# FFN up products from high and low float32r parts over 128 + 64 features, ranks in another PSUM bank, attention's output transposed in its own stage

## The edit

- The up products: the weights are scaled by the norm weight and split once, on GpSimd, in a high float32r part and the rest. The transposed normed rows are split in the same way, the high part by ScalarE, the rest by VectorE. Features are taken as 128 + 64. The 64 last ones are transposed twice, so that partitions 0 to 63 hold their high part and 64 to 127 their rest. Five float32r products of 274 columns take the place of two float32 products of 273.
- VectorE makes the two subtractions between the reductions of the head norm. Hidden step 2 takes ScalarE's SiLU itself and no longer tanh with a second VectorE operation. Hidden step 1 comes earlier.
- The ranks use bank 5, and the third chunk of queries and keys bank 2.
- Attention's output is transposed in the same period in which it is made, behind the second up step; its sum of squares and root move with it.

```diff
-            w(mem.w12[:, :, 0, :], I["attn_w1"].rearrange("(k p) n -> p k n", k=2))
-            w(mem.w12[:, :, 1, :], I["attn_w2"].rearrange("(k p) n -> p k n", k=2))
+            for j, n in enumerate(("attn_w1", "attn_w2")):
+                w(w12[:, 0, j, :], I[n][0:128, :])
+                for half in range(2):
+                    w(w12[half * 64:half * 64 + 64, 1, j, :], I[n][128:D, :])
...
-                    scale(w12[:, k, j, :], lnw[:, 2, k:k + 1])
+                    scale(w12[:, k, j, :], mem.lnf[:, k:k + 1])
+                    step(PO.tensor_copy(mem.w12s[0][:, k, j, :], w12[:, k, j, :]), 1)
+                    step(PO.tensor_tensor(mem.w12s[1][:, k, j, :], w12[:, k, j, :], mem.w12s[0][:, k, j, :].bitcast(f32),
+                                          ALU.subtract), 1)
...
-    SC, QK, REST, FB, QT = (0, 1, 4, 5), (7, 4, 5), (0, 1, 6), (4, 0, 6, 4), (0, 6, 0)
+    LE = L + 1
+    SC, QK, REST, FB, QT = (0, 1, 4, 5), (7, 5, 2), (0, 1, 6), (4, 0, 6, 4), (0, 6, 0)
...
+        xs, xl = sb("x2_t_hi", [128, 2, LE], f32r), sb("x2_t_lo", [128, LE], f32r)
...
@@ VectorE @@
                         V.tensor_reduce(ss[:, q * H2:(q + 1) * H2], qb[:, q * NQK:(q + 1) * NQK].rearrange("p (h d) -> p h d", d=DH),
                                         AX.X, ALU.add).then_inc(front_step, 1)
+                        if k and q < 2:
+                            k.x2_rest(q)
...
                     self.rotated(0)
+                    if k:
+                        k.hidden(1)
                     self.times_cos(2)
                     self.cos_plus_sin(1)
                     self.rotated(1)
-                    if k:
-                        k.hidden(1)
...
+                def x2_rest(self, k):
+                    if k == 0:
+                        self.wait(x2_a)
+                        V.tensor_tensor(xl[:, 0:L], bank[3][:, 0:L], xs[:, 0, 0:L].bitcast(f32), ALU.subtract).then_inc(x2_lo, 1)
+                    else:
+                        tail = xs[64:128, 1, 0:L]
+                        V.tensor_tensor(tail, bank[4][64:128, 0:L], tail.bitcast(f32), ALU.subtract).then_inc(x2_lo, 1)
...
                 if t:
                     t.logits_in()
-                if o:
-                    o.destinations()
...
                     f.features(0)
                     if b:
-                        b.half_silu(2)
+                        b.hidden(2)
                     f.features(1)
-                    if b:
-                        b.hidden_of_half(2)
                     f.features(2)
...
@@ ScalarE @@
-                def copy_t(self, ready, done, k):
-                    self.wait(ready)
-                    A(xb[:, :, :], two(k, L), ACT.Copy).then_inc(done, 1)
+                def copy_t(self):
+                    self.wait(at_t)
+                    A(xb[:, :, :], two(2, L), ACT.Copy).then_inc(at_a, 1)
+
+                def x2_hi(self):
+                    self.wait(x2_t)
+                    A(xs[:, :, 0:L], mem.psum[:, 3:5, 0:L], ACT.Copy).then_inc(x2_a, 1)
 
                 def silu(self, m):
                     self.wait(f_mm, m, 4)
-                    if m < 2:
+                    if m < 3:
                         A(th[:, m, :], bank[FB[m]][:, 0:L], ACT.Silu).then_inc(f_silu, 1)
...
-                if b:
-                    b.sumsq(0, att[:, b.lane], att_done, att_ss)
-                    b.copy_t(at_t, at_a, 2)
...
                     f.rest(0, 1, 2)
-                if b:
-                    for m in range(2):
-                        b.silu(m)
-                if f:
-                    f.features(0)
-                if b:
+                if a:
+                    Back(a_).sumsq(0, att[:, a_.lane], att_done, att_ss)
+                if b:
+                    b.silu(0)
+                if a:
+                    Back(a_).copy_t()
+                if b:
+                    b.silu(1)
                     b.silu(2)
                 if f:
-                    f.features(1, 2)
+                    f.features(0, 1, 2)
...
@@ TensorE @@
-                def qk(self, b):
+                def qk(self, o):
                     self.wait(lat_done)
                     for q in range(NCH):
-                        if b and q == 1:
-                            b.wait(x2_a)
+                        if o and q == 1:
+                            o.wait(rk_read)
...
                 def norm2_t(self):
                     self.wait(xn2_done)
-                    transpose_rows(xn2, x2_t, 4)
+                    for q in range(NCH):
+                        TR(bank[3][:, q * CH:(q + 1) * CH], xn2[:, q, 0:128], ident)
+                    for q in range(NCH):
+                        TR(bank[4][0:64, q * CH:(q + 1) * CH], xn2[:, q, 128:D], ident)
+                        last = MM(bank[4][64:128, q * CH:(q + 1) * CH], xn2[:, q, 128:D], ident, start=True, stop=True)
+                    last.then_inc(x2_t, 1)
 
                 def up(self, m):
                     if m == 0:
-                        self.wait(x2_a)
+                        self.wait(x2_lo, 1, 2)
                     if m == 3:
                         self.wait(f_d, 0, 4)
+                    parts = [(0, 0, xs[:, 0]), (1, 0, xs[:, 0]), (0, 0, xl), (0, 1, xs[:, 1]), (1, 1, xs[:, 1])]
                     for j in range(2):
-                        for kk in range(2):
-                            last = MM(bank[FB[m] + j][:, 0:L], w12[:, kk, j, m * 128:(m + 1) * 128], xb[:, kk, :],
-                                      start=(kk == 0), stop=(kk == 1))
+                        for n, (part, kk, x) in enumerate(parts):
+                            last = MM(bank[FB[m] + j][:, 0:LE], w12[part][:, kk, j, m * 128:(m + 1) * 128], x[:, :],
+                                      start=(n == 0), stop=(n == len(parts) - 1))
                     last.then_inc(f_mm, 1)
...
+                if a:
+                    a.state(0)
+                    a.state(1)
                 if b:
                     if t:
                         t.wait(h2_done)
-                    b.att_t()
-                if a:
-                    a.state(0)
-                    a.state(1)
-                if b:
                     b.project()
...
+                if o:
+                    if a:
+                        a.wait(sc_d, 2 * NCH - 1, 2 * NCH)
+                    o.ranks()
                 if a:
                     a.values(2, [0])
                     a.sums_t(0)
-                if o:
-                    if t:
-                        t.wait(fl_a)
-                    o.ranks()
...
                     b.up(1)
+                if a:
+                    if f:
+                        f.wait(qk_copied, 2, NCH)
+                    elif t:
+                        t.wait(lg_read)
+                    Back(a_).att_t()
+                if b:
                     if f:
                         f.wait(rest_a, 2, NCH)
                     b.up(2)
+                if b:
+                    b.up(3)
+                if b:
+                    if a:
+                        a.wait(at_a)
                     b.down(0)
-                    b.up(3)
                     b.down(1)
```

More of the change, by code:

```diff
@@ L100, in __init__ @@
         self.wlat = self.sb("w_latent", [LAT, NQK + NREST])
-        self.w12, self.w3 = self.sb("w_12", [KD, 2, 2, HID]), self.sb("w_3", [128, HID // 128, D])
+        self.w12s = [self.sb(f"w_12_{n}", [128, 2, 2, HID], f32r) for n in ("hi", "lo")]
+        self.w3 = self.sb("w_3", [128, HID // 128, D])
         self.wr = self.sb("w_router", [KD, 2, CW])
-        self.lnw = self.sb("norm_weights", [KD, 3, 2])
+        self.lnw = self.sb("norm_weights", [KD, 2, 2])
+        self.lnf = self.sb("ffn_norm_weight", [128, 2])
         self.qkw = self.sb("qk_norm_w", [CH, 2, DH])
@@ L136, in patches @@
         bias = sb("tok_bias", [128, D])
+        w12 = sb("w_12", [128, 2, 2, HID])
         ld_w, ld_c = sem("tok_w_loaded"), sem("const_loaded")
@@ L187, in _ @@
                 w(mem.wr[:, k, 0:E], I["ffn_router_w"].rearrange("e (k p) -> k p e", k=2)[k], allow_slow_non_contiguous=True)
-            for j, n in enumerate(("attn_ln_w", "attn_memn_w", "attn_ffn_ln_w")):
+            for j, n in enumerate(("attn_ln_w", "attn_memn_w")):
                 w(mem.lnw[:, j, :], I[n].rearrange("(k p) -> p k", k=2), allow_slow_non_contiguous=True)
+            norm = I["attn_ffn_ln_w"].rearrange("(p o) -> p o", o=1)
+            w(mem.lnf[:, 0:1], norm[0:128])
+            for half in range(2):
+                w(mem.lnf[half * 64:half * 64 + 64, 1:2], norm[128:D])
             w(mem.qkw[:, 0, :], I["attn_qn_w"].partition_broadcast(CH))
@@ L315, in _ @@
                 step(PO.tensor_tensor(o[:, 2, :], tmp_e[:, 0, :], tmp_e[:, 1, :], ALU.add))
-            pool.wait_ge(mem.ld, 16 * 18)
-            wcomp, wproj, w12, lnw = mem.wcomp, mem.wproj, mem.w12, mem.lnw
+            pool.wait_ge(mem.ld, 16 * 24)
+            wcomp, wproj, lnw = mem.wcomp, mem.wproj, mem.lnw
```

(54 more changed lines are left out.)

## What the kernel has to compute

```python
x_norm = rmsnorm(x, ln_w)
latent = jax.nn.silu(x_norm @ w_comp)
qkv = latent @ w_qkv
...
out = (out_num / den).reshape(Bx, Lx, D)
out = rmsnorm(out, memn_w)
attn_out = out @ w_proj * jax.nn.silu(latent @ w_outgate)
x = x + attn_out
xn = rmsnorm(x, ffn_ln_w)
ffn_out = jax.nn.silu(xn @ w1) * (xn @ w2) @ w3
return x + ffn_out
```

## Where the time went without the edit

| what | value |
|---|---|
| time, median of 3 runs | 2089.78 us (2087.83 to 2091.14) |
| the profiled execution's own time | 2090.61 us |
| its span | 2088.5 us |
| TensorE busy | 1906.6 us (91%) |
| VectorE busy | 1344.0 us (64%) |
| ScalarE busy | 1156.4 us (55%) |
| GpSimd busy | 761.4 us (36%) |

### One profiled run, no edit

One profiled execution on the slowest core, in us unless ns is written; L12 is line 12 of the kernel. 1 busy time (PEld: TensorE's weight loads), 2 busy tenths in 40 slices (PEclk: granted clock), 3 DMA queues, 4 the chain that ended last, 5 costly groups with the idle time before them and its releaser, 6 DMA issues. The chain is left out here.

```text
span 2088.5 us, 46697 instructions
## 1 busy us (share of the span) xinstructions
PE 1906.6 (91%) x15392; PEld 1649.6 (79%) x15392; DVE 1344.0 (64%) x4451; ACT 1156.4 (55%) x2670; POOL 761.4 (36%) x702
## 2 busy tenths in 40 slices
PE   3899479999999999999999999972999999999997
PEld 3897267777777777777777777752999999999997
DVE  4222458988889898989898989842444444444442
ACT  2554346666666666666676766622545454454542
POOL 4100011343434343444444444431344443444444
PEclk9999759999999999999999999985999999999999
DMA  9862300111111111111111111115778878787884
GB/s 249 161 132 60 75 9 18 30 33 29 33 29 33 29 33 29 33 29 33 29 33 29 33 29 33 34 30 152 175 185 183 190 176 194 173 195 178 187 186 91
DMA packets 211702, 187.47 MB, mean 90 GB/s; under 512 B 52532, under 2 KB 192792, under 8 KB 211544
## 3 DMA queue, kind: packets, MB, share of 16 engines
q1 hardware_dynamic: 179480, 157.11, 28.3%
q0 software_dynamic: 32112, 29.23, 9.7%
HBM read 140.31 MB, written 48.09 MB: 90 GB/s over the span
## 5 line engine op out<-in xcount | busy, mean ns | idle before, releaser
L1633 POOL DMA_INDIRECT out<-task_out,task_ids x159 | 266.5, 1676 | 390.8 <-DVE task_out L1566 334.9
L1675 PE MATMUL psum<-task_w,task_hidden 128*128 128x192 f32 x1908 | 318.9, 326 | 0.5 <-DVE task_out L1564 0.5
L1675 PEld LDWEIGHTS psum<-task_w,task_hidden 128*128 128x128 f32 x1908 | 308.9, 190 | 0.8 <-issue 0.8
L1176 POOL DMA_INDIRECT dispatched<-rows,dest x192 | 220.0, 1146 | 106.7 <-issue 55.2
L1342 PE MATMUL psum<-back_t,w 96*128 96x273 f32 x1024 | 249.3, 396 | 2.5 <-ACT back_t L1039 2.5
L1342 PEld LDWEIGHTS psum<-back_t,w 96*128 96x128 f32 x1024 | 194.6, 191 | 52.3 <-ACT qk L995 7.9
L1592 ACT ACTIVATE task_w_hi<-task_w 128x768 fp32r<-128x768 f32 x106 | 83.8, 838 | 258.0 <-DMA task_b<-expert_b 258.0
L1602 ACT ACTIVATE task_hidden<-psum,task_b 128x384 f32<-128x384 f32 x318 | 182.2, 580 | 78.9 <-PE psum L1664 77.8
L1139 POOL TENSOR_TENSOR v_ext<-v,gate_tmp 91x576 f32<-91x576 f32 x32 | 37.3, 1165 | 406.1 <-DVE gate_tmp L710 406.1
L1564 DVE TENSOR_TENSOR task_out<-psum,task_b 128x192 f32<-128x192 f32 x159 | 56.8, 358 | 147.2 <-PE psum L1675 147.2
L352 PE MATMUL psum<-w_class,pixels_t 128*128 128x192 f32 (+1 forms) x840 | 140.6, 334 | 11.9 <-DVE pixels_t L255 11.9
(11 more groups left out here) (217 smaller groups left out, 4506.5 us busy)
## 6 DMA issues: line engine op xcount, KB each, us to landing
task_w<-in_ffn_w SPq DMA_DIRECT2D x53, 576.0 KB, 4.3
task_w<-in_ffn_w SPq DMA_DIRECT2D x53, 384.0 KB, 4.5
task_w<-in_ffn_w SPq DMA_DIRECT2D x106, 192.0 KB, 4.5
pixels<-in_x SPq DMA_DIRECT2D x28, 672.0 KB, 12.1
task_rows<-dispatched SPq DMA_DIRECT2D x53, 288.0 KB, 3.4
h<-tokens SPq DMA_DIRECT2D x34, 204.8 KB
h_again<-tokens SPq DMA_DIRECT2D x34, 204.8 KB
out<-h SPq DMA_DIRECT2D x32, 204.8 KB
```

Source lines behind the costliest of these rows:

```text
L1176: PO.indirect_dma_start(out=mem.xs, out_offset=bass.IndirectOffsetOnAxis(ap=di[:, t.lane, q, j:j + 1], axis=0), in_=row[:, t.lane, j, q, : ...
L1633: nc.gpsimd.indirect_dma_start(out=out, out_offset=bass.IndirectOffsetOnAxis(ap=ids[:, u % 4, q:q + 1], axis=0), in_=ys[:, p, q, :], in_of ...
L1675: last = MM(DOWN[q % 2][:, 0:D], hid[:, p, m, q * 128:(q + 1) * 128], w2[:, p, m, :], start=(m == 0), stop=(m == NM - 1))
```

## Timing with the edit

Slower: a run takes 9.6% more time than it did.

| what | before | after |
|---|---|---|
| median | 2090.46 us (4 runs, 2087.83 to 2092.53) | 2311.26 us (4 runs, 2281.98 to 2322.95) |
| profiled execution, its span | 2090.61, 2088.5 us | 2320.69, 2318.8 us |
| mean granted clock of TensorE | 0.961 | 0.872 |

The kernel became slower: ratio 1.096, 95% interval 1.093 to 1.099, taken from the two lower of the four executions after; the medians give 1.106. The profiled execution is one of the upper two. The spread of the times after is part of the finding, since they follow the mean clock: 0.891 in the execution of 2281.98 us, 0.872 in that of 2322.95 us.

What follows compares the result with a forecast made beforehand. TensorE was taken to set the pace, with VectorE close behind. The start-of-period gain (0.68 + 0.53 us), less 0.4 us, plus a little, gave about 1.1 us over 32 sequences, 35 us: 2054 us, range 2022 to 2077.

Steps and rivals of the forecast that it cites:

- The float32r up products start 0.12 us apart and save 2.8 us a sequence.: Up steps on TensorE: 40 float32r matmuls of 274 columns take 4.9 us instead of 7.7 us, 2.8 us less per sequence.
- Strongest way to the other side: Up steps: weight loads hold float32r starts 0.17 to 0.19 us apart, nothing saved, about 2100 us; slower was given 0.08.
- The two subtractions delay the features, and TensorE will wait for VectorE behind the up steps.: Query and key stage: two VectorE subtractions, 0.43 us each, stand ahead of the features, so TensorE waits behind the up steps.
- Where the change acts, TensorE sets the pace; yet of the up steps' saving nothing is left, since TensorE then waits for VectorE.: Sequences part: TensorE busy 778.6 of 800 us, but VectorE's 31.2 us a period is close, so the up-step saving is lost.
- The transposition moved away gives back its 0.68 us and the 0.53 us wait ahead of it.: Start of the period: attention's transposition moves behind the second up step, taking 0.68 + 0.53 us from the start.
- a little: An unsized extra gain added to the start-of-period term, within the total of about 1.1 us a sequence.
- The transposition of the normed rows costs 0.4 us more.: Normed rows' transposition on TensorE: three added float32 matmuls cost an estimated 0.4 us more.
- A wait of TensorE is free when another engine sets the pace.: Whole period: an assumption not written in the prediction, which gave TensorE's waiting for VectorE no clock cost.

## Afterwards

### Why the prediction was wrong

The prediction was 2054 us, faster; the kernel before takes 2090.46 us and the changed one 2311.26 us.

**The main cause.** In each period (one pass of the pipeline, from one first state product to the next) TensorE makes the score products and then the state products, which need the values that GpSimd has scaled. Moving attention's transposition to a later place emptied the stretch between the score products and the first state product. There TensorE now waits 1.1 to 1.4 us for GpSimd's values, and behind that wait the granted clock falls from 1.00 to 0.50 (2.4 to 1.2 GHz) in about half the periods. It mostly stays there 27 or 31 us: the same 340 matmul records took 36.18 us in a period at full clock and 49.6 us in the next. That is 168 of the 220 us that the 31 periods grew by (mean 41.86 us after and 34.77 before, median at full clock 36.18 and 34.52). Two runs show it: with three matmuls whose result is never read put into that one wait the changed kernel took 2134.8 us at a clock of 1.00; with the same matmuls in the other, longer wait of 1.5 us, ahead of the first transposition of queries and keys, it took 2306.53 us at 0.85. That it was the move that emptied the stretch is read from the timelines: before, a wait of 0.53 us and then 0.60 us of transposition stood there, and the clock fell in no period behind the second; after, it is 1.13 us of waiting in one period and 1.44 in the next. No run put the transposition back alone. Why only some periods fall is open, since falls stand behind waits of either length.

Step by step:

- *The float32r up products start 0.12 us apart and save 2.8 us a sequence.* The distance is right, 0.127 us, and the overlap of starts, not the 290 ns duration of a record, is what counts. The saving was mis-sized: the 40 are busy 5.74 us where float32 took 7.70, so 1.96 us. The forecast set 40 distances between starts against a busy time that has the last record's end in it, and each of the two groups starts slowly (the second record comes 0.21 to 0.35 us behind the first).
- *Strongest way to the other side: their weight loads hold them at 0.17 to 0.19 us and the time is 2100 us.* It did not happen. Nor did they lower the clock: with the up products back in float32 and the rest of the change kept, the clock still fell to a mean of 0.87 over the middle of this part (2438.22 us).
- *The two subtractions delay the features, and TensorE will wait for VectorE behind the up steps.* Right that it waits, 1.5 us now; but the sum put the delay itself at nothing. From the start of the query and key products to the first features it was 11.36 us before (1012.31 to 1023.67) and 12.06 us after (960.74 to 972.80): 0.70 us more in every period.
- *Where the change acts, TensorE sets the pace; yet of the up steps' saving nothing is left, since TensorE then waits for VectorE.* The second half is right, and it undoes the first: from the query and key products on, VectorE's chain had no slack even before. With 2.9 us of up products taken away from the kernel before, its period stayed at 34.6 us and the time rose to 2097.68 us.
- *The transposition moved away gives back its 0.68 us and the 0.53 us wait ahead of it.* Wrong. The step read that transposition as the end of the chain. In the trace before, GpSimd's value operation ended at 1032.19 us (1031.02 + 1.17), and the state product started at 1032.24: the transposition and its wait stood in the shadow of GpSimd, which follows VectorE's gate. In every second period the state product started 0.31 us behind GpSimd's end instead of 0.05, so the transposition held it up by 0.26 us at most there. The move turned 0.60 us of work into waiting for next to nothing. The stretch from features to state product did get shorter by 0.37 us in the mean (8.68 to 8.31), mainly because VectorE's gate comes earlier: GpSimd's values started 7.35 us behind the first features before, and 7.00 or 7.24 us after. One VectorE multiplication less stands ahead of the gate; that this is the reason was not tested apart. The forecast added "a little" (0.3 us) to this term without a source.
- *The transposition of the normed rows costs 0.4 us more.* Mis-sized: 1.74 us against 0.48, so 1.26 us (1.32 to the first query and key product). About 0.5 us of that is the alternation of transpositions and float32 matmuls: with each kind in a row of its own it took 1.21 us, and the median period fell from 36.31 to 35.79 us (both with matmuls filling the two waits).
- *A wait of TensorE is free when another engine sets the pace.* This was not written down, but the sum rested on it, since every term was taken at full clock. It is the step that failed by most: the clock made 168 us. The terms at full clock, 1.32 and 0.70 us more and 0.37 us less, make up the 1.66 us by which the median period grew, 51 us in all.

The Trainium skill, "TensorE: Matmul & The Clock Gate", section "HAM oscillation — how this bites in real kernels", tells that waits between bursts of matmuls put TensorE back to half clock. The traces agree (0.50 behind the wait). The same page, section "Why this matters for your kernels", advises against idle gaps longer than any of these; here 1.1 to 1.4 us was enough at this place, so the measurement decides.

How long the clock stays low seems to depend on what comes next. Behind the state products stand 30 us of mostly narrow products (91 or 96 columns, many over 32 rows or columns) and transpositions, and in all 13 long falls the clock came back only while the wide ones (384 and 432 columns) ran. With 2.9 us of up products taken away from the kernel before, the falls lay elsewhere, among the down and transposition steps, and lasted 3.4 us each. And with both waits of the changed kernel filled, one fall of 17 us came in the narrow stretch, with no wait above 0.12 us in the 10 us ahead of it. That the narrow products keep the clock low, or bring it down, is read from these places, not isolated by a run.

### What to carry to other kernels

Before you remove work from an engine's queue, ask what the instruction behind it waits for; if that comes from a slower chain, the removed work was filling a wait, and for TensorE such a wait may cost the clock of all that follows. Read the granted clock by period, not only its mean, and if it falls, put work that is due anyway (a transposition, a product of another stage) into the wait that stands ahead of the fall. Ask also in which stretch of a period a saving on TensorE lies. In the up products, where TensorE then waits for VectorE's chain, 2.9 us less was worth nothing; in the normed rows' transposition, ahead of the products that start that chain, 0.52 us less came back in full.

### What the runs showed of the hardware

- A wait of 1.1 to 1.4 us behind short score products brought, in about half the periods, a fall of the clock that mostly lasted 27 or 31 us; a wait of 1.5 us some 8 us earlier, behind wider products (192 and 274 columns), brought none by itself (clock 1.00 over 900 us).
- One fall of 17 us (clock 0.50) began with no wait of TensorE above 0.12 us in the 10 us ahead of it, among products of at most 128 columns.
- Matmuls whose result is never read, 1.5 us a period, made the kernel 176 us faster (2311.26 to 2134.8 us).
- Three float32 matmuls alternating with three transpositions over 91 x 64 took 0.5 us more than the same ones grouped.
- Float32 products over 128 and 64 rows in turn started 0.32 us apart, those over 96 rows twice 0.23 us, at about the same 273 columns.
